# LN2 statistics by an accumulating residual and a ScalarE square, with quantisation moved behind the next residual

## The edit

In the token loop the residual becomes a `scalar_tensor_tensor` that also writes the row sums. The `bn_stats` of LN2, their aggregate and the semaphore `st2` are gone; ScalarE makes the negative mean from the sum and takes the sum of squares with a `Square` pass over the tile. On VectorE the residual of tile n now stands ahead of the quantisation of tile n - 1. The block maxima, scales and inverses of the quantisation lie in PSUM (in `tr`) in this loop, and in one SBUF buffer `small` for the weights. GpSimd adds the FFN bias of tile n - 1 first, once the Q by z products are there, and the projection bias of tile n + 3 after it, with no wait for the quantisation.

```diff
+    rsum = sbt("rsum", [128, 4], F32)
+    ssq = sbt("ssq", [128, 4], F32)
-    am = sbt("am", [128, 32], F32)
-    s6 = sbt("s6", [128, 32], F32)
-    inv = sbt("inv", [128, 32], F32)
+    small = sbt("small", [128, 96], F32)
...
-        def quant(src, dst, done):
+        def quant(src, dst, done, t):
+            am, s6, inv = t[:, 0:32], t[:, 32:64], t[:, 64:96]
...
-            e.tensor_tensor(x, att[:], x, ALU.add).then_inc(rs1, 1)
-
-        def stats2(n):
-            q, x = n % 4, xs2(n)
-            e.drain()
-            e.bn_stats(bns(n, 0), x[:, 0:512])
-            e.bn_stats(bns(n, 1), x[:, 512:1024])
-            e.drain()
-            e.bn_aggr(mv[:, 2 * q:2 * q + 2], bn(n))
-            e.drain()
-            e.tensor_scalar(nm[:, q:q + 1], mv[:, 2 * q:2 * q + 1], -1.0, None, ALU.mult).then_inc(st2, 1)
+            q = n % 4
+            e.scalar_tensor_tensor(x, att[:], 1.0, x, ALU.mult, ALU.add,
+                                   accum_out=rsum[:, q:q + 1]).then_inc(rs1, 1)
...
+            if n < NT:
+                residual1(n)
             if 1 <= n <= NT:
                 e.wait_ge(nr2, n)
                 if n >= 3:
                     e.wait_ge(xtr[n % 3], 16 * (n // 3))
-                quant(l2s(n - 1), xds(n - 1), xq)
-            if n < NT:
-                residual1(n)
-                stats2(n)
+                quant(l2s(n - 1), xds(n - 1), xq, tr[:, 0:192].bitcast(F32))
...
-            e.wait_ge(st2, n + 1)
-            e.activation(lv[:, q:q + 1], mv[:, 2 * q + 1:2 * q + 2], AF.Ln, bias=eps5[:])
-            e.drain()
-            e.activation(rstd[:, q:q + 1], lv[:, q:q + 1], AF.Exp, scale=-0.5)
-            e.drain()
-            e.activation(nb[:, q:q + 1], nm[:, q:q + 1], AF.Identity, scale=rstd[:, q:q + 1])
+            e.wait_ge(rs1, n + 1)
+            e.activation(nm[:, q:q + 1], rsum[:, q:q + 1], AF.Copy, bias=0.0, scale=-1.0 / D)
             e.drain()
             if n >= 2:
                 e.wait_ge(xq, n - 1)
+            e.activation(l2s(n), xs2(n), AF.Square, bias=nm[:, q:q + 1], accum_out=ssq[:, q:q + 1])
+            e.drain()
+            e.activation(lv[:, q:q + 1], ssq[:, q:q + 1], AF.Ln, bias=eps5[:], scale=1.0 / D)
+            e.drain()
+            e.activation(rstd[:, q:q + 1], lv[:, q:q + 1], AF.Exp, scale=-0.5)
+            e.drain()
+            e.activation(nb[:, q:q + 1], nm[:, q:q + 1], AF.Identity, scale=rstd[:, q:q + 1])
+            e.drain()
             e.activation(l2s(n), xs2(n), AF.Identity, bias=nb[:, q:q + 1],
                          scale=rstd[:, q:q + 1]).then_inc(nr2, 1)
...
         for n in range(NT + 1):
-            if n + 3 < NT:
-                if n >= 1:
-                    e.wait_ge(xq, n)
-                add_bp(n + 3)
             if n >= 1:
                 e.wait_ge(qzc, min(2 * n + 10, 64))
-                if n < NT:
-                    e.wait_ge(st2, n + 1)
                 add_bf(n - 1)
+            if n + 3 < NT:
+                add_bp(n + 3)
```

More of the change, by code:

```diff
@@ L122, in build_nc @@
     rs1 = sem("rs1")
-    st2 = sem("st2")
     nr2 = sem("nr2")
@@ L501, in vector_program @@
                     e.wait_ge(ttr, use_no[("w", j - 2)] + 1)
-                quant(l2s(j), xds(j), wfq)
+                quant(l2s(j), xds(j), wfq, small[:])
         e.wait_ge(ttr, use_no[("w", 7)] + 1)
@@ L623, in norm2 @@
             q = n % 4
-            e.wait_ge(st2, n + 1)
-            e.activation(lv[:, q:q + 1], mv[:, 2 * q + 1:2 * q + 2], AF.Ln, bias=eps5[:])
+            e.wait_ge(rs1, n + 1)
+            e.activation(nm[:, q:q + 1], rsum[:, q:q + 1], AF.Copy, bias=0.0, scale=-1.0 / D)
+            e.drain()
+            if n >= 2:
+                e.wait_ge(xq, n - 1)
+            e.activation(l2s(n), xs2(n), AF.Square, bias=nm[:, q:q + 1], accum_out=ssq[:, q:q + 1])
+            e.drain()
+            e.activation(lv[:, q:q + 1], ssq[:, q:q + 1], AF.Ln, bias=eps5[:], scale=1.0 / D)
             e.drain()
@@ L630, in norm2 @@
             e.drain()
-            if n >= 2:
-                e.wait_ge(xq, n - 1)
             e.activation(l2s(n), xs2(n), AF.Identity, bias=nb[:, q:q + 1],
```

## What the kernel has to compute

```python
# x: (8, 4096, 1024) f32; 16 heads of 64
n1 = layernorm(x)
q, k, v = n1 @ W_qkv.T                     # split in heads
q, k = exp(-0.5 * q**2), exp(-0.5 * k**2)
kv = k.T @ v                               # per head, over all tokens
z = 1 / (q @ k.sum(tokens) + 1e-6)
x = x + (q @ kv * z) @ W_proj.T + b_proj
n2 = layernorm(x)                          # LN2
# MX quantisation: blocks of 32 features, scale = max|block| / 7.5, FP6 E2M3 grid
x = x + dequant(mx(n2)) @ dequant(mx(weight)).T + bias
```

## Baseline

| what | value |
|---|---|
| median of 3 runs (lowest, highest) | 676.59 us (676.32, 677.05) |
| the profiled execution's own time | 677.76 us |
| its span, slowest core (all cores) | 676.1 us (671.8 to 676.1) |
| busy: PE, DVE, ACT, POOL | 606.5, 444.1, 331.6, 156.7 us |
| chain that ended last | PE 74%, DVE 9%, DVEq 4%, DMA 4%, ACT 3% |
| steady loop: 16 projection matmuls begin at | 586.29 and 597.08 us, 10.79 us apart |
| its 16 FFN or 16 Q matmuls | 3.45 us; 8 projection matmuls 1.73 us |
| the five operations of a quantisation, L472 to L480 | 1220, 181, 353, 1225, 1226 ns |
| residual L541, final addition L557, aggregate L549, negation L551 | 1225, 1218, 209, 154 ns |
| small ScalarE operations L625, L627, L629 | 297, 205, 297 ns |
| TensorE's granted clock 400 to 640 us, and 640 to 676 us | 1.00, 0.86 of full speed |

### One profiled run, no edit

One profiled execution on the slowest core, in us unless ns is written; L12 is line 12 of the kernel. 1 busy time (PEld: TensorE's weight loads), 2 busy tenths in 40 slices (PEclk: granted clock), 3 DMA queues, 4 the chain that ended last, 5 costly groups with the idle time before them and its releaser, 6 DMA issues.

```text
span 676.1 us, 10019 instructions; the slowest of 8 cores (671.8 to 676.1 us)
## 1 busy us (share of the span) xinstructions
PE 606.5 (90%) x3008; PEld 281.8 (42%) x3008; DVE 444.1 (66%) x681; ACT 331.6 (49%) x599; POOL 156.7 (23%) x78
## 2 busy tenths in 40 slices
PE   0299999999999999987799999999999999999755
PEld 0144444444444444433344444444444444444321
DVE  3223446656655674452788888888888878888773
ACT  2261333333343333388666566666666666663220
POOL 1000000000000000050244444354444445444230
PEclk9999999999999999989999999999999999999988
DMA  8981348769764443123023464435444353442222
GB/s 187 196 194 30 94 125 187 127 170 189 145 167 124 125 95 94 47 63 125 16 63 128 107 141 94 141 112 131 129 113 140 94 141 97 150 117 90 78 93 78
DMA packets 78915, 80.07 MB, mean 118 GB/s; under 512 B 64144, under 2 KB 64144, under 8 KB 77968
## 3 DMA queue, kind: packets, MB, share of 16 engines
q1 hardware_dynamic: 77568, 71.06, 38.3%
q0 software_dynamic: 1296, 8.39, 8.2%
HBM read 55.57 MB, written 16.78 MB: 107 GB/s over the span
## 4 chain that ended last, share of the span: by engine, by line
PE 74%; DVE 9%; DVEq 4%; DMA 4%; ACT 3%; issue 2%; ACTq 2%; SPq 0%
PE att L278 15%; PE mm L300 14%; PE att L332 14%; PE ffp L342 14%; PE mm L278 13%; DMA xr<-x 4%; DVE y L478 2%; PE kvp L309 2%; DVE am L472 2%; DVEq L545 2%; DVE xdb L480 1%; DVEq L450 1%; ACTq L609 1%; PE ffp L287 1%; PE tr L264 1%
## 5 line engine op out<-in xcount | busy, mean ns | idle before, releaser
L711 POOL TENSOR_TENSOR xr<-xr,kt 128x1024 f32<-128x1024 f32 x32 | 75.7, 2370 | 253.1 <-DVE xdb L480 132.4
L332 PE MATMUL att<-wk_sb,wv_sb 128*128 128x512 bf16 x512 | 121.9, 382 | 9.1 <-DVE xr L541 7.2
L342 PE MATMUL ffp<-wd_sb,ln_tm 128*128 128x512 bf16 x512 | 119.8, 388 | 9.5 <-DVE xr L557 6.2
L300 PE MATMUL mm<-lnT,wq_sb 128*128 128x512 bf16 x512 | 116.0, 379 | 0.0
L278 PE MATMUL mm<-wk_sb,lnT 128*128 128x512 bf16 x480 | 110.4, 383 | 0.0
L278 PE MATMUL att<-wv_sb,lnT 128*128 128x512 bf16 x480 | 109.8, 379 | 0.0
L467 DVE CAST vt<-att 128x512 bf16<-128x512 f32 x60 | 41.5, 691 | 96.7 <-PE att L278 96.7
L715 POOL TENSOR_TENSOR xr<-xr,kt 128x1024 f32<-128x1024 f32 x32 | 75.6, 2363 | 81.1 <-DVE wv_sb L529 57.2
L342 PEld LDWEIGHTS ffp<-wd_sb,ln_tm 128*128 128x128 bf16 x512 | 51.0, 100 | 73.4 <-issue 15.8
L332 PEld LDWEIGHTS att<-wk_sb,wv_sb 128*128 128x128 bf16 x512 | 50.2, 98 | 71.1 <-issue 12.9
L300 PEld LDWEIGHTS mm<-lnT,wq_sb 128*128 128x128 bf16 x512 | 50.0, 98 | 59.4
(11 more groups left out here) (72 smaller groups left out, 567.4 us busy)
## 6 DMA issues: line engine op xcount, KB each, us to landing
xr<-x SPq DMA_DIRECT2D x64, 512.0 KB, 4.3
out<-xr SPq DMA_DIRECT2D x32, 512.0 KB, 2.9
l<-wf SPq DMA_DIRECT2D x8, 512.0 KB, 5.8
wv_sb<-wv POOLq DMA_DIRECT2D x2, 1024.0 KB, 20.0
wq_sb<-wq POOLq DMA_DIRECT2D x2, 1024.0 KB, 11.8
xr<-wp POOLq DMA_DIRECT2D x2, 1024.0 KB, 11.9
wk_sb<-wk POOLq DMA_DIRECT2D x2, 512.0 KB, 11.6
wk_sb<-wk POOLq DMA_DIRECT2D x1, 1024.0 KB, 17.4
```

The source lines that it names most:

```text
L300: m = e.matmul(mm[i % 2], w_cols(wq, c, 128 * c8, 128), lnT[:, c * NTOK + st * 512:c * NTOK + (st + 1) * 512], start=(c == 0), stop=(c == 7))
L332: m = e.matmul(mm[2 + g], qs(8 * st + c)[:, (n % 4) * 128:(n % 4 + 1) * 128], w_half(wk, c, g), start=(c == 0), stop=(c == 7))
L342: m = e.matmul(kvp[g], xdT(n)[:, 128 * c:128 * (c + 1)], w_cols(wd, c, 512 * g), start=(c == 0), stop=(c == 7))
L711: e.tensor_tensor(xs2(n), xs2(n), bp_bc, ALU.add).then_inc(xb, 1)
```

## Expected

It took TensorE to bound the steady loop and a serial loop of residual, statistics, normalisation and quantisation to bound the tail. 9.3 us less, 1 back and perhaps 0.8 gained made 9 us: 667.5 us from 676.6, range 664.5 to 672.

## Measured

The kernel now needs 1.2% less time.

| | before | after |
|---|---|---|
| median of 4 runs (lowest, highest) | 676.82 us (676.32, 677.65) | 669.21 us (667.93, 670.87) |
| ratio, 95% interval | | 0.9881 [0.9861, 0.9901] |
| profiled execution's own time; spans of its cores | 677.76; 671.8 to 676.1 us | 669.85; 660.6 to 668.2 us |
| busy on the slowest core: PE, DVE, ACT, POOL | 606.5, 444.1, 331.6, 156.7 us | 603.6, 388.8, 375.5, 154.9 us |
| tiles 0 to 2: from the transposes of the K'V matrix to the first 16 Q matmuls behind an FFN, median of the cores | 51.0 us | 48.3 us |

The ratio is 8.1 us of 676.8.

A forecast was written before the change was run, and what follows sets the result against it.

The forecast's parts named there:

- The steady loop gains and loses nothing: Steady token loop: TensorE is busy all the time at 10.79 us a tile, so the change can win nothing there.
- a longer ScalarE list and a quantisation 6 us later still fit: Steady loop: ScalarE goes from 7.1 to 8.6 us a tile, under 10.79; transpose still lands some 2 us ahead of its FFN.
- Four tile intervals of the tail fall from 40 to 31 us: Tail after the last Q chunks: residual no longer waits for the previous tile's quantisation; four intervals fall from 40 to about 31 us.
- 1 us comes back in the last tile: End of the tail: the last tile loses 1 us, since its quantisation queues behind a residual.
- The transpose, put at 2.8 us: Tail: the transpose takes 2.8 us in the quantisation-to-residual loop that spans two tiles, 7.7 us each.
- The FFN ahead of a projection, put at 3.45 us: Tail: the FFN takes 3.45 us in the same two-tile loop, as does the projection.
- 0.8 us gained at the loop's start: Start of the token loop: perhaps 0.8 us gained.
- The strongest way to the other side: Steady loop: late, slowed transpose or ScalarE delaying denominator matmuls costs TensorE 1 us on 28 tiles, about 696 us; slower: 0.05.

## Looking back

### Why the prediction was right in time and range, and what it left out

The forecast was 667.5 us (664.5 to 672) and the kernel took 669.2. The main cause of the gain is the new order on VectorE, which ends the serial loop of a tile's residual, statistics, normalisation and quantisation in the tail. With that order alone undone the kernel took 676.06 us, that is 6.6 of the 8.1 us given back. The tail is here the stretch from the last Q matmuls to the end. That the total came out so near is in part luck. On core 3, the slowest before and after, the tail gave 3.6 us, not 8.3, and the last Q matmuls began 4.3 us earlier, not 0.8. Point by point:

- The steady loop gains and loses nothing: right. TensorE is busy 40.00 of 40 us in the steady loop before and after. The argument that a longer ScalarE list and a quantisation 6 us later still fit was right too: no matmul waits there.
- Four tile intervals of the tail fall from 40 to 31 us and 1 us comes back in the last tile, net 8.3: about right for the typical core, 71.7 to 64.0 us or 7.7. It failed for the core that sets the time. There the four intervals took 37.1 us (residuals from 607.37 to 644.51 us) and the stretch from the last Q matmuls to the end shrank only from 71.7 to 68.1 us. Two terms were too small. The transpose, put at 2.8 us, took 4.62 once, and on four other cores 4.2 to 4.5. The FFN ahead of a projection, put at 3.45 us from the busy stretch, took 5.30 twice after TensorE had been idle for 2.0 us ahead of it. Together that is 1.8 and 3.7 of the 6.1 us missing. The granted clock of 5 us slices was 0.79 and 0.66 there, between the two levels 2.4 and 1.2 GHz, so part of each slice ran at the lower one. With 42 idle-filling matmuls added to the tail the clock stayed at 1.00 there, no FFN of the tail ran slow, and the kernel took 665.82 us. But a wait like this one does not always cost: on the other seven cores 14 waits of 1.6 to 1.95 us ahead of the same FFNs were followed by full speed. The Trainium skill, "TensorE: Matmul & The Clock Gate", section "What's actually happening", says that the array is throttled to half clock by default and that activity releases it; core 3 and the run with the added matmuls agree.
- 0.8 us gained at the loop's start: too small. From the transposes of the K'V matrix to the first Q chunk behind an FFN the median core needed 48.3 us instead of 51.0, so 2.8. On the slowest core the first two tiles, which have no FFN beside them and are bound by the serial work, took 18.0 us instead of 19.7 (317.70 to 335.74 us, 318.95 to 338.61 before), and in the kernel before, 8 projection matmuls of the third tile took 3.14 us instead of 1.73, with the granted clock at 0.90 and 0.93 in the two 10 us slices around them. Another 1.2 us of this core's 4.3 were already there when the loop began; the forecast had no term for that.
- The forecast spoke of durations as if they were fixed, and gave no time to where the block maxima and scales lie or to GpSimd's new order. This is the step that was missing, and it is worth more than the whole gain. The new order on its own made the kernel 5.5% slower, since the two Q by z products then ran beside a GpSimd addition and took 2.92 us instead of 0.76, and VectorE, still with the statistics, needed 11.9 us a tile on average, where the loop had taken 10.79. With the new order and the statistics moved, but the scales in SBUF and GpSimd's list as before, the kernel took 678.77 us, no gain. The scales in PSUM are worth 3.0 us (671.57 us without them), GpSimd's later start 6.0 us (673.64 us without it), each give or take 2 us. The forecast was right because these parts kept the durations at what the rows of before showed, and that was luck: it had no reason to count on it.
- The strongest way to the other side is a late transpose or ScalarE holding up the denominators: neither cost anything in the steady loop. The real danger was the collision between VectorE and GpSimd. The trace of the kernel before already showed it (start, length, what): the operation on 32 elements a partition in the last quantisation took 1.06 us instead of 0.18, with two GpSimd additions beside it:

```profile
655.47 4.68 POOL L715 TENSOR_TENSOR xr<-xr,kt 128x1024 f32<-128x1024 f32 x2 [7.74 <-DVE nm L551]
...
659.13 1.06 DVE L474 TENSOR_SCALAR s<-am 128x32 f32<-128x32 f32 x1
```

So each part has its own task. The order takes the quantisation off the loop; the statistics' move makes room on VectorE for it; the later start of GpSimd and the scales in PSUM keep the two engines off each other. How much room the move makes is shown with the old side parts: with the order changed and nothing else the kernel took 714.03 us, with the statistics moved as well 678.77. Not separated: what the move gains with both side parts in place, since no run had those and `bn_stats`.

### What to carry to other kernels

When an order changes, ask for each operation which operation of another engine it will now stand beside, and not only what it waits for: a duration read from the trace holds for its old neighbours. In a stretch that is a serial chain, look for an engine's list order that closes the loop before looking for work to remove. And where a chain leaves TensorE idle for 2 us or more at a time, price its next matmuls at both clocks (16 took 3.45 or 5.30 us here) and widen the range, since the slowest of eight cores sets the time.

### What the runs showed of the hardware

- A VectorE product with both inputs in SBUF stood still while a GpSimd addition ran, for its whole length: two products of together 0.76 us took 2.91 to 2.94 us beside one of 2.35 us. It went in both directions: GpSimd's addition took 3.34 us behind a stalled product. The Trainium skill, "SBUF — State Buffer", section "Who interferes with whom", says that a VectorE instruction with two SBUF inputs contends with a GpSimd instruction that reads SBUF and that one with at most one SBUF input outside the 2-port modes does not; the traces of these products agree on both.
- A `tensor_scalar` of 32 elements a partition from SBUF to SBUF, with one input, stalled as well (1.39 and 1.06 us instead of 0.18), while a reciprocal of that size did not (0.35 us beside an addition, and 0.35 without one). With both ends in PSUM the `tensor_scalar` took 0.20 us beside the same additions.
- An operand in PSUM cost next to nothing here: the two large products took 1222 ns with PSUM scales and 1226 with SBUF ones, the two small steps 200 and 367 ns against 181 and 353.
